# A transformer layer on eight cores: first layer norm with tokens on partitions, turned by TensorE or by DMA, and the first four V blocks run by weight tile

## The chip, the cores and the metric

The kernel runs as one program on all 8 cores of one Trainium2 chip. Each core takes 1,024 of the 8,192 tokens; the cores exchange nothing. The metric is the device time in microseconds of the slowest core.

## What is computed

One layer of a pre-norm transformer with 2,048 channels: an attention among the 16 heads of a token, then a feed-forward with 8,192 hidden channels of which the two largest of each four are kept.

```python
x = x + attn(layernorm(x))          # x: (1, 8192, 2048) f32
x = x + ffn(layernorm(x))

def layernorm(x):                   # eps 1e-5, no scale, no bias
    return (x - mean(x)) / sqrt(var(x) + eps)

def attn(x):
    q, k = split_qk(x @ Wq.T) * SCALE, split_qk(x @ Wk.T)   # 2 x 16 heads of 64
    v = x @ Wv.T                                            # 16 heads of 128
    att = softmax(q k^T over the heads of one token)
    out = (att[:H,:H] - lam * att[H:,H:]) @ v               # lam from lq1, lk1, lq2, lk2
    return rmsnorm(out) * (1 - LAM_INIT) @ Wo.T + bo

def ffn(x):
    h = silu(x @ w_gate) * (x @ w_up)
    return two_of_four(h) @ w_down
```

The change touches only how `layernorm(x)` of the first line is computed and how its result comes to lie with channels on partitions.

## The kernel before

**Tiling.** A core's 1,024 tokens are two halves, A and B, of 512 (`hf` 0 and 1), each of four blocks of 128 tokens (`b` 0 to 3 and 4 to 7). `act[hf]` holds a half's normalised activations in bf16 with channels on partitions, as 16 chunks of 128 channels by 512 tokens. TensorE's work is a list of dense blocks (`BLOCKS`): each is 16 matmuls 128x128 by 512 columns into one PSUM bank. The order is 16 V blocks, 16 Q, 16 K of half A; then Q and K of half B alternating, with the attention of half A between them; and so on to the down projection of half B. A Q, K, O, gate, up or down block uses one weight tile of 512 KB. V blocks come out with tokens on partitions: four V blocks (one per block of 128 tokens) share four weight tiles of 512 KB, each of which holds four of the 16 channel chunks.

**Order and queues.** Every engine's program is written out by hand along `BLOCKS`. SyncE loads constants, x and all weight tiles in one queue; the tiles go to eight slots `ws`, and a slot is loaded again when the last block that reads it has ended (L250 to L275). Blocks write the three banks `pd0` to `pd2` in turn, and block n waits until block n-3 has left its bank (`emptied`, L386). V, Q and K blocks leave through ScalarE: V to `vtk` (L499), from where POOL stores it to `vd` in HBM (L288); Q and K to `qA`, `kA` (L510). POOL's queue also loads x blocks 6 and 7 (L293), `kd` and `v` for the attention, and x of half B again, for the residual, into `x1B` (L315).

**First layer norm.** x is laid out by the host with channels on partitions (`x_d`). The blocks of half A are loaded straight into `x1A`, where they stay as the residual; blocks 4 to 7 go to two buffers `xsb`. For one block: VectorE casts x to bf16 (`ln1_cast`, L547); ScalarE squares it (`ln1_square`, L440); TensorE multiplies both by a matrix of 1/2048, 16 + 16 matmuls of 128 columns, which leaves mean and mean square of each token on all partitions (`ln1_sums`, L333, L336); ScalarE squares the mean (L446), VectorE takes the variance (L556), ScalarE takes Ln and Exp of it (L448, L452), and VectorE subtracts (L557) and multiplies into `act` (L561). Blocks 0 and 1 are summed ahead of dense block 0, blocks 2 and 3 behind dense blocks 0 and 1, and blocks 4 to 7 between Q blocks of half A, by the table `LN1_AT` (L65): cast and square at that Q block, sums one block later, and the rest two blocks later.

```python
LN1_AT = {4: AT["q", 0, 0] + 1, 5: AT["q", 0, 0] + 4, 6: AT["q", 0, 0] + 9, 7: AT["q", 0, 0] + 12}
```

Of the kernel before, what the change touches and what calls it, by code (L numbers as in the profile page):

```python
# [33 lines left out]
C_BO, C_PM, C_EPS, C_RMS, C_LQ = 0, 16, 18, 19, 24  # L34
# [69 lines left out]
def build_program():  # L104
# [3 lines left out]
    x_d = nc.dram_tensor("x", [8, 128, NCH * 128], F32, kind="ExternalInput").ap()  # L108
    wq_d = nc.dram_tensor("wq", [NCH, 128, DIM], BF16, kind="ExternalInput").ap()
# [7 lines left out]
    ones_d = nc.dram_tensor("ones", [128, 256], BF16, kind="ExternalInput").ap()  # L117
# [24 lines left out]
    xbb = [place("xbb%d" % k, 2048, BF16, at=at_b + 4096 * k) for k in range(2)]  # L142
    sqb = [place("sqb%d" % k, 2048, BF16, at=at_b + 8192 + 4096 * k) for k in range(2)]
    m2a = [place("m2a%d" % k, 128, F32, at=at_b + 16384 + 512 * k) for k in range(2)]
    vra = [place("vra%d" % k, 128, F32, at=at_b + 18432 + 512 * k) for k in range(2)]
    rsa = [place("rsa%d" % k, 128, BF16, at=at_b + 20480 + 256 * k) for k in range(2)]
# [30 lines left out]
    ones = place("ones_s", 256, BF16)  # L177
# [4 lines left out]
    cm = place("cm", 4, F32)  # L182

# [5 lines left out]
    def sem(name):  # L189
# [4 lines left out]
    xr_in = sem("x_residual_in")  # L194
# [3 lines left out]
    l1_cast, l1_sq, l1_mm, l1_m2 = sem("ln1_cast"), sem("ln1_square"), sem("ln1_sums"), sem("ln1_mean2")  # L198
    l1_var, l1_log, l1_rs, l1_cen, l1_ap = (sem("ln1_var"), sem("ln1_log"), sem("ln1_rstd"), sem("ln1_centred"),
                                            sem("ln1_applied"))  # L200
# [35 lines left out]
    def ln1_banks(b):  # L236
        if b % 2 == 0:
            return lg[:, 0:128], lg[:, 512:640]
        return po[0][:, 0:128], pm[:, 0:128]
# [4 lines left out]
    eps_col = cst[:, C_EPS:C_EPS + 1]  # L244
    rms_col = cst[:, C_RMS:C_RMS + 1]

    with nc.Block("main") as blk:
# [3 lines left out]
        def _(e):  # L251
# [6 lines left out]
            e.dma_start(cst[:, :], cst_d).then_inc(c_in, 16)  # L258
            e.dma_start(ones[:, :], ones_d).then_inc(c_in, 16)
            e.dma_start(xs_of(0), x_d[0]).then_inc(x_in[0], 16)  # L260
            for w in range(4):
                tile_in(w)
                if w < 3:
                    e.dma_start(xs_of(w + 1), x_d[w + 1]).then_inc(x_in[w + 1], 16)  # L264
            for w in range(4, 8):
                tile_in(w)
            for b in (4, 5):
                e.dma_start(xs_of(b), x_d[b]).then_inc(x_in[b], 16)
# [54 lines left out]
        def _(e):  # L323
# [506 lines left out]
```

## Time and profile before

| | us |
|---|---|
| median of 3 runs | 1846.75 (1846.57 to 1846.91) |
| the profiled execution, its own time | 1846.9 |
| its span, first to last instruction, core 0 | 1845.3 |
| the spans of the other cores | 1843.5 to 1844.5 |
| TensorE busy | 1810.3 (98%) |
| VectorE, ScalarE, POOL busy | 711.7, 363.0, 75.3 |
| moved by DMA | 308 MB, mean 167 GB/s |

The profile is of one execution, on the slowest core. Its own time is longer than its span by the 1.6 us around it. A busy time counts an engine's instructions from start to end; matmuls overlap, so the distance of their starts tells their cost, not their duration. "Idle before, releaser" is how long the engine had stood still and what its last wait was for.

### The profile page before, as it was taken

What the parts mean: (1) busy time and instruction counts of PE and PEld (TensorE: products, weight loads), DVE (VectorE), ACT (ScalarE), POOL (GpSimd) and SP (SyncE); (2) the same over time, 40 slices, a digit from 0 to 9 for tenths busy, and PEclk for the clock granted to TensorE, in tenths of its full rate; (3) what the DMA queues carried; (4) which work ended last, traced back from release to release, by engine and by line L of the source; (5) the groups of instructions that cost most, each with busy time, mean ns of one, the idle gap of its engine ahead of it and who ended that gap; (6) DMA issues with size and microseconds to landing.
All of it is one profiled execution on the core that took longest, in us unless ns stands there. A gap on an engine that the chain in (4) does not pass through costs nothing.

```text
span 1845.3 us, 25272 instructions; the slowest of 8 cores (1843.5 to 1845.3 us)
## 1 busy us (share of the span) xinstructions
PE 1810.3 (98%) x9461; PEld 844.3 (46%) x9640; DVE 711.7 (39%) x1068; ACT 363.0 (20%) x447; POOL 75.3 (4%) x124
## 2 busy tenths in 40 slices
PE   5999999999999999999999999999999999999999
PEld 3454444444444444444444444444444444444444
DVE  4030155354545453454243335443343143323411
ACT  3135566312322321221200001000000000000000
POOL 0100111002000000000000000100000000000000
PEclk9999999999999999999999999999999999999999
DMA  7564666456545445444744454644444444444445
GB/s 248 191 216 145 195 180 178 147 171 188 176 163 163 164 154 166 161 152 148 232 158 148 150 192 160 194 156 153 149 157 151 149 157 151 149 156 152 150 156 150
DMA packets 91221, 308.05 MB, mean 167 GB/s; under 512 B 10464, under 2 KB 18912, under 8 KB 89568
## 3 DMA queue, kind: packets, MB, share of 16 engines
q1 hardware_dynamic: 83328, 279.16, 46.8%
q0 software_dynamic: 7776, 27.27, 4.8%
q8 instruction: 80, 1.31, 0.3%
q14 instruction: 37, 0.30, 0.1%
HBM read 285.42 MB, written 12.58 MB: 161 GB/s over the span
## 4 chain that ended last, share of the span: by engine, by line
PE 96%; DVE 1%; DMA 1%; issue 1%; ACT 0%; SPq 0%; DVEq 0%; ACTq 0%
PE pd L411 88%; PE pd L401 6%; DMA ws<-wv 1%; PE lg L360 1%; PE po L371 0%; PE pm L379 0%; PE lg L333 0%; PE lg L336 0%; PE po L333 0%; PE pm L336 0%; ACT L474 0%; DVE xbb L557 0%; SPq L256 0%; SPq L264 0%; DVE mhl L668 0%
## 5 line engine op out<-in xcount | busy, mean ns | idle before, releaser
L411 PE MATMUL pd<-act,ws 128*128 128x512 bf16 x5507 | 1215.3, 379 | 8.1 <-issue 2.1
L411 PEld LDWEIGHTS pd<-act,ws 128*128 128x128 bf16 x5632 | 549.0, 98 | 656.6
L411 PE MATMUL pd<-hid,ws 128*128 128x512 bf16 x2006 | 442.7, 379 | 3.4 <-DVE x1A L737 0.7
L411 PEld LDWEIGHTS pd<-hid,ws 128*128 128x128 bf16 x2048 | 199.7, 98 | 242.6 <-issue 3.8
L727 DVE TENSOR_TENSOR hid<-gs,pd 128x512 bf16<-128x512 f32 x128 | 90.7, 708 | 481.1 <-PE pd L411 458.6
L524 ACT ACTIVATE gs<-pd 128x512 f32<-128x512 f32 x128 | 76.5, 598 | 768.9 <-PE pd L411 749.7
L401 PE MATMUL pd<-ws,act 128*128 128x512 bf16 x501 | 112.7, 381 | 6.3 <-DMA ws<-wv 4.5
L737 DVE TENSOR_TENSOR x1B<-x1B,pd 128x512 f32<-128x512 f32 x64 | 43.6, 687 | 152.2 <-PE pd L411 143.8
L737 DVE TENSOR_TENSOR x1A<-x1A,pd 128x512 f32<-128x512 f32 x64 | 44.2, 700 | 108.0 <-PE pd L411 105.1
L401 PEld LDWEIGHTS pd<-ws,act 128*128 128x128 bf16 x512 | 49.8, 98 | 65.4 <-issue 7.0
L645 DVE TENSOR_TENSOR act<-po,rso 128x512 bf16<-128x512 f32 x32 | 34.1, 1065 | 86.8 <-ACT rso L478 86.6
L610 DVE TENSOR_REDUCE amx<-lg 128x32 f32<-128x1024 f32 x16 | 19.8, 1240 | 71.2 <-PE lg L360 71.2
L524 ACT ACT_TABLE_LOAD x20 | 25.7, 1283 | 79.5 <-PE pd L411 76.6
L510 ACT ACTIVATE kB<-pd 128x512 bf16<-128x512 f32 x16 | 37.4, 2339 | 19.4 <-PE pd L411 19.4
L510 ACT ACTIVATE kA<-pd 128x512 bf16<-128x512 f32 x16 | 37.4, 2335 | 19.6 <-PE pd L411 19.6
L517 ACT ACTIVATE sq<-x1B 128x512 f32<-128x512 f32 x16 | 10.1, 632 | 125.7 <-DVE x1B L713 125.7
L499 ACT ACTIVATE vtk<-pd 128x512 bf16<-128x512 f32 x32 | 19.1, 596 | 74.9 <-PE pd L401 74.9
L556 DVE TENSOR_TENSOR vra<-lg,m2a 128x128 f32<-128x128 f32 x4 | 1.2, 292 | 78.1 <-ACT m2a L446 78.1
L470 ACT ACTIVATE sqo<-po 128x512 bf16<-128x512 f32 x32 | 20.2, 633 | 53.0 <-PE po L371 53.0
L464 ACT ACTIVATE ex<-lg 128x1024 bf16<-128x1024 f32 x16 | 16.4, 1025 | 69.9 <-DVE lg L614 69.8
L639 DVE STREAM_TRANSPOSE bd<-dm 32x256 bf16<-32x256 bf16 x64 | 27.9, 436 | 5.7 <-DVE dm L632 3.4
L474 ACT ACTIVATE pm<-pm,cst_s 128x512 f32<-128x512 f32 x32 | 25.3, 789 | 11.9 <-PE pm L379 11.8
(101 smaller groups left out, 767.7 us busy)
## 6 DMA issues: line engine op xcount, KB each, us to landing
ws<-wg SPq DMA_DIRECT2D x128, 512.0 KB, 3.4
ws<-wu SPq DMA_DIRECT2D x128, 512.0 KB, 3.4
ws<-wd SPq DMA_DIRECT2D x128, 512.0 KB, 3.4
ws<-wv SPq DMA_DIRECT2D x32, 512.0 KB, 4.2
ws<-wq SPq DMA_DIRECT2D x32, 512.0 KB, 4.5
ws<-wk SPq DMA_DIRECT2D x32, 512.0 KB, 3.4
ws<-wo SPq DMA_DIRECT2D x32, 512.0 KB, 3.8
x1A<-x SPq DMA_DIRECT2D x4, 1024.0 KB, 13.4
```

What stands on the lines that cost most here:

```text
L401: ins = e.matmul(bank[:, :], act[hf][:, tok:tok + 128], w_slot(w)[:, 512 * (c % 4):512 * (c % 4 + 1)], start=(c == 0), stop=(c == NCH - 1))
L411: ins = e.matmul(bank[:, :], w_slot(w)[:, 128 * c:128 * (c + 1)], rhs, start=(c == 0), stop=(c == NCH - 1))
L470: e.activation(sqo[:, :], po[k][:, :], AF.Square).then_inc(a_sq, 1)
L474: e.activation(pm[:, :], pm[:, :], AF.Ln, bias=eps_col).then_inc(a_log, 1)
L499: e.activation(vtk[evicted_v % 4][:, :], pd[n % 3][:, :], AF.Copy).then_inc(v_ev, 1)
L510: e.activation(dst, src, AF.Copy).then_inc(qk_ev, 1)
L524: e.activation(gs[gi % 2][:, :], pd[n % 3][:, :], AF.Silu).then_inc(silu, 1)
L610: e.tensor_reduce(amx[:, :], l3, AX.X, ALU.max).then_inc(a_mx, 1)
L639: e.transpose(bd[u % 2][rows, :].rearrange("p (g c) -> p g c", g=8)[:, :, 32 * tp:32 * tp + 32], dm[rows, :].rearrange("p (g c) -> p g c", ...
L645: e.tensor_tensor(act[u // 8][:, :].rearrange("p (h t) -> p h t", h=H)[:, :, t0:t0 + 32], po[k][:, :].rearrange("p (t h) -> p h t", h=H), ...
L727: e.tensor_tensor(hid_chunk(q, s), gs[gi % 2][:, :], bank[:, :], ALU.mult).then_inc(hid, 1)
L737: e.tensor_tensor(x1_chunk(hf, co), x1_chunk(hf, co), bank[:, :].rearrange("p (b t) -> p b t", b=4), ALU.add).then_inc(yad, 1)
```

## The change

1. x is also given with tokens on partitions (`xt_d`), and the first layer norm works on that. VectorE takes `bn_stats` of four pieces of 512 columns and `bn_aggr` (`ln1_stats`), ScalarE takes Ln and Exp of one column (`ln1_rstd`), and one `tensor_scalar` of VectorE writes the normalised block to `xn` in bf16 (`ln1_norm`). Cast, squares and sums are gone.
2. Half A is turned by TensorE: 16 transposes per block into two banks (`ln1_turn`; the identity stands in `ones`), which ScalarE evicts to `act` (`ln1_evict`).
3. Half B is turned by one DMA transpose per block, issued from ScalarE's queue (`ln1_turn_dma`). Statistics, root and transpose stand at `LN1_AT`, one block later and two blocks later.
4. The first four V blocks are run by weight tile (`first_values`): a piece is the four matmuls of one tile for one block, and the fourth block uses the bank `po0`.
5. The first x block is loaded in two halves, ahead of everything; constants are loaded after the first four weight tiles; x of half A is loaded again into `x1A` for the residual, by POOL at the first Q block, ahead of x blocks 6 and 7.

```diff
@@ sync @@
-            e.dma_start(cst[:, :], cst_d).then_inc(c_in, 16)
-            e.dma_start(ones[:, :], ones_d).then_inc(c_in, 16)
-            e.dma_start(xs_of(0), x_d[0]).then_inc(x_in[0], 16)
+            for k in range(2):
+                cols = slice(1024 * k, 1024 * (k + 1))
+                e.dma_start(xs_of(0)[:, cols], xt_d[0][:, cols]).then_inc((x_first, x_in[0])[k], 16)
+            e.dma_start(ones[:, :], ones_d).then_inc(o_in, 16)
+            e.dma_start(xs_of(1), xt_d[1]).then_inc(x_in[1], 16)
             for w in range(4):
                 tile_in(w)
-                if w < 3:
-                    e.dma_start(xs_of(w + 1), x_d[w + 1]).then_inc(x_in[w + 1], 16)
+                if w < 2:
+                    e.dma_start(xs_of(w + 2), xt_d[w + 2]).then_inc(x_in[w + 2], 16)
+            e.dma_start(cst[:, :], cst_d).then_inc(c_in, 16)
@@ gpsimd @@
+                if n == AT["q", 0, 0]:
+                    e.wait_ge(l1_nrm, 4)
+                    for b in range(4):
+                        e.dma_start(x1[0][:, 2048 * b:2048 * (b + 1)], x_d[b]).then_inc(xr_in[0], 16)
@@ tensor @@
+            def ln1_turn(b):
+                e.wait_ge(l1_nrm, b + 1)
+                for k in range(2):
+                    if b >= 2:
+                        e.wait_ge(l1_ev, 2 * (b - 2) + k + 1)
+                    for c in range(8):
+                        at = 128 * (8 * k + c)
+                        ins = e.transpose(turned(b, k)[:, 128 * c:128 * (c + 1)], xn[b % 2][:, at:at + 128],
+                                          ones[:, 256:384])
+                    ins.then_inc(l1_pt, 1)
+
+            def first_values(n, pieces):
+                for k in pieces:
+                    e.wait_ge(l1_ev, 2 * n + 1 + k // 2)
+                    e.wait_ge(w_in[k], 16)
+                    for c in range(4 * k, 4 * k + 4):
+                        tok = HALF * c + 128 * n
+                        ins = e.matmul(bank_of(n)[:, :], act[0][:, tok:tok + 128], ws[k][:, 512 * (c % 4):512 * (c % 4 + 1)],
+                                       start=(c == 0), stop=(c == NCH - 1))
+                    if k == 3:
+                        ins.then_inc(blk_mm, 1)
...
-            ln1_sums(0)
-            ln1_sums(1)
-            for n in range(NB):
+            e.wait_ge(o_in, 16)
+            ln1_turn(0)
+            first_values(0, (0,))
+            ln1_turn(1)
+            first_values(0, (1,))
+            first_values(1, (0, 1))
+            ln1_turn(2)
+            for n in range(2):
+                first_values(n, (2,))
+            first_values(2, (0, 1, 2))
+            first_values(0, (3,))
+            ln1_turn(3)
+            for n in (1, 2):
+                first_values(n, (3,))
+            first_values(3, range(4))
+            for n in range(4, NB):
                 dense(n)
-                if n < 2:
-                    ln1_sums(n + 2)
-                for b in (4, 5, 6, 7):
-                    if n == LN1_AT[b] + 1:
-                        ln1_sums(b)
@@ scalar @@
+            def ln1_rstd(b):
+                e.wait_ge(l1_mv, b + 1)
...
+                e.activation(lrs[b % 2][:, :], lmv[b % 2][:, 1:2], AF.Ln, bias=eps_col).then_inc(l1_log, 1)
+                e.wait_ge(l1_log, b + 1)
+                e.activation(lrs[b % 2][:, :], lrs[b % 2][:, :], AF.Exp, scale=-0.5).then_inc(l1_rs, 1)
+
+            def ln1_evict(b):
+                for k in range(2):
+                    e.wait_ge(l1_pt, 2 * b + k + 1)
+                    e.activation(act_block(b)[:, 8 * k:8 * (k + 1)],
+                                 turned(b, k).rearrange("p (c t) -> p c t", c=8), AF.Copy).then_inc(l1_ev, 1)
+
+            def ln1_turn_dma(b):
+                e.wait_ge(l1_nrm, b + 1)
+                e.dma_start_transpose(act_block(b), xn[b % 2][:, :]).then_inc(l1_in[b], 16)
...
+            for b in range(4):
+                ln1_rstd(b)
+                ln1_evict(b)
@@ vector @@
+            def ln1_stats(b):
...
+                    e.bn_stats(lst[b % 2][:, 6 * k:6 * k + 6], xs_of(b)[:, 512 * k:512 * (k + 1)]).then_inc(l1_st, 1)
+                e.wait_ge(l1_st, 4 * (b + 1))
+                e.bn_aggr(lmv[b % 2][:, :], lst[b % 2][:, :]).then_inc(l1_mv, 1)
+
+            def ln1_norm(b):
+                e.wait_ge(l1_mv, b + 1)
+                e.wait_ge(l1_rs, b + 1)
...
+                if b >= 6:
+                    e.wait_ge(l1_in[b - 2], 16)
+                e.tensor_scalar(xn[b % 2][:, :], xs_of(b), lmv[b % 2][:, 0:1], lrs[b % 2][:, :],
+                                ALU.subtract, ALU.mult).then_inc(l1_nrm, 1)
...
+            for b in range(4):
+                ln1_stats(b)
+                ln1_norm(b)
+            e.wait_ge(c_in, 16)
```

**TensorE at the start.** Before, the sums of a block (`xbb` and `sqb` are its cast and its squares) stand ahead of whole V blocks, each of which reads four weight tiles (ws_65 to ws_68) in turn:

```order
L333 MATMUL lg<-xbb_53,ones_s 128x128 x16
L336 MATMUL lg<-sqb_55,ones_s 128x128 x16
L333 MATMUL po<-xbb_54,ones_s 128x128 x16
L336 MATMUL pm<-sqb_56,ones_s 128x128 x16
L401 MATMUL pd<-ws_65,act_43 128x512 x4
L401 MATMUL pd<-ws_66,act_43 128x512 x4
L401 MATMUL pd<-ws_67,act_43 128x512 x4
L401 MATMUL pd<-ws_68,act_43 128x512 x4
```

In the changed kernel the same stretch reads (`xn` is a normalised block, the rows of `ones_s,xn` are transposes, ws_63 to ws_66 are weight tiles 0 to 3):

```order
1 L348 MATMUL lg<-ones_s,xn_53 128x128 x16
2 L359 MATMUL pd<-ws_63,act_43 128x512 x4
3 L348 MATMUL po<-ones_s,xn_54 128x128 x8
4 L348 MATMUL pm<-ones_s,xn_54 128x128 x8
5 L359 MATMUL pd<-ws_64,act_43 128x512 x4
6 L359 MATMUL pd<-ws_63,act_43 128x512 x4
7 L359 MATMUL pd<-ws_64,act_43 128x512 x4
8 L348 MATMUL lg<-ones_s,xn_53 128x128 x16
9 L359 MATMUL pd<-ws_65,act_43 128x512 x8
10 L359 MATMUL pd<-ws_63,act_43 128x512 x4
11 L359 MATMUL pd<-ws_64,act_43 128x512 x4
12 L359 MATMUL pd<-ws_65,act_43 128x512 x4
```

TensorE's first twelve matmuls on V now need tiles 0 and 1 alone; tile 3 is first needed by the piece behind the last of these rows.

**ScalarE in the Q blocks of half A.** Before, around x block 4 (`sqb` squares, `m2a`, `vra`, `rsa` the roots):

```order
34 L510 ACTIVATE qA<-pd 128x2x256 x2
35 L440 ACTIVATE sqb_55<-xsb_79 128x2048
36 L510 ACTIVATE qA<-pd 128x2x256 x2
37 L446 ACTIVATE m2a_57<-lg 128x128
38 L448 ACTIVATE vra_59<-vra_59,cst_s 128x128
39 L452 ACTIVATE rsa_61<-vra_59 128x128
```

And in the changed kernel:

```order
33 L535 ACTIVATE qA<-pd 128x2x256 x3
34 L471 ACTIVATE lrs_59<-lmv_57,epst 128x1
35 L473 ACTIVATE lrs_59<-lrs_59 128x1
36 L535 ACTIVATE qA<-pd 128x2x256
37 L483 DMA_TRANSPOSE act_44<-xn_53 128x16x128
38 L535 ACTIVATE qA<-pd 128x2x256 x2
```

The square is gone, and a DMA transpose is issued between the evictions of two Q blocks; this comes four times.

**POOL's queue at the same place.** The loads of `x1A` are new and stand ahead of those of x blocks 6 and 7 (`xsb`):

```order
23 L300 DMA vd<-vtk_76 128x512
24 L326 DMA x1A<-x 128x2048 x4
25 L305 DMA xsb_77<-xt 128x2048
26 L305 DMA xsb_78<-xt 128x2048
27 L313 DMA kd_61<-kA 128x1024
```

Before, the rows of `xsb` followed the last row of `vd` directly.

## Rows read from the trace of the kernel before

**Rows 1.** The page: TensorE's busy tenths in 40 slices.

```profile
PE   5999999999999999999999999999999999999999
```

**Rows 2.** TensorE's waits from 43 us to the end, largest group: total, times, longest.

```profile
PE pd L411 <- issue: 2.4, 15, 0.2
```

**Rows 3.** TensorE's timeline: start, us, what [idle before, released by].

```profile
12.69 1.86 PE L333 MATMUL lg<-xbb,ones_s 128*128 128x128 bf16 x16 [12.69 <-ACT sqb L440]
...
16.77 1.05 PE L333 MATMUL po<-xbb,ones_s 128*128 128x128 bf16 x16 [0.69 <-ACT sqb L440]
...
21.25 2.54 PE L401 MATMUL pd<-ws,act 128*128 128x512 bf16 x11 [2.53 <-DMA ws<-wv]
25.79 1.70 PE L401 MATMUL pd<-ws,act 128*128 128x512 bf16 x4 [2.00 <-DMA ws<-wv]
27.28 1.91 PE L333 MATMUL lg<-xbb,ones_s 128*128 128x128 bf16 x16
...
40.23 21.96 PE L401 MATMUL pd<-ws,act 128*128 128x512 bf16 x99 [1.28 <-DVE act L561]
```

**Rows 4.** Busy times by stretch; the clock is the column behind POOL.

```profile
25.50:28.90 3.40, 3.11 (x20) 2.20 (x21) 1.63 (x2) 0.96 (x1) 0.00 (x0) 0.57 1.06 358
```

**Rows 5.** ScalarE's timeline: the squares of x blocks 0 to 3, V3.

```profile
9.34 1.28 ACT L440 ACT_TABLE_LOAD   x1 [9.34 <-DMA x1A<-x]
...
14.72 1.91 ACT L440 ACTIVATE sqb<-x1A 128x2048 bf16<-128x2048 f32 x1 [2.17 <-DMA x1A<-x]
...
19.43 1.91 ACT L440 ACTIVATE sqb<-x1A 128x2048 bf16<-128x2048 f32 x1 [1.34 <-DMA x1A<-x]
...
24.55 1.91 ACT L440 ACTIVATE sqb<-x1A 128x2048 bf16<-128x2048 f32 x1 [1.25 <-DMA x1A<-x]
...
43.94 0.60 ACT L499 ACTIVATE vtk<-pd 128x512 bf16<-128x512 f32 x1 [4.30 <-PE pd L401]
```

**Rows 6.** A stretch (last: DMA share, GB/s), slices of 1.5 us, SyncE's issues of five tiles.

```profile
19.40:36.00 16.60, 12.69 (x98) 8.16 (x101) 11.01 (x9) 6.55 (x11) 0.69 (x1) 0.90 0.98 336
```

```profile
GB/s 0 133 94 251 341 344 303 322 317 339 330 314 374 303 333 292 371 360 344 374 328 360 328 292 79 0 87 87 0 16 309 350 352 366 178 104 3 87 0 5
```

```profile
6.28 5.20 SPq L256 DMA_DIRECT2D ws<-wv  x5
```

**Rows 7.** Groups by line: busy us, mean ns of one.

```profile
L547 DVE CAST xbb<-x1A 128x2048 bf16<-128x2048 f32 x4 | 4.9, 1227 | 13.7 <-DMA x1A<-x 13.5
L557 DVE TENSOR_TENSOR xbb<-x1A,po 128x2048 bf16<-128x2048 f32 x2 | 4.6, 2278 | 0.0
L610 DVE TENSOR_REDUCE amx<-lg 128x32 f32<-128x1024 f32 x16 | 19.8, 1240 | 71.2 <-PE lg L360 71.2
L737 DVE TENSOR_TENSOR x1A<-x1A,pd 128x512 f32<-128x512 f32 x64 | 44.2, 700 | 108.0 <-PE pd L411 105.1
L556 DVE TENSOR_TENSOR vra<-lg,m2a 128x128 f32<-128x128 f32 x4 | 1.2, 292 | 78.1 <-ACT m2a L446 78.1
L464 ACT ACTIVATE ex<-lg 128x1024 bf16<-128x1024 f32 x16 | 16.4, 1025 | 69.9 <-DVE lg L614 69.8
```

**Rows 8.** POOL's timeline: one of the stores of V in a steady stretch.

```profile
86.56 0.54 POOL L288 DMA_DIRECT2D vd<-vtk  x1 [2.91 <-ACT vtk L499]
```

**Rows 9.** ScalarE's evictions of the Q blocks on either side of the sums.

```profile
95.74 0.60 ACT L510 ACTIVATE qA<-pd 128x512 bf16<-128x512 f32 x1 [1.06 <-PE pd L411]
...
100.98 0.60 ACT L510 ACTIVATE qA<-pd 128x512 bf16<-128x512 f32 x1 [4.64 <-PE pd L411]
```

**Rows 10.** The four loads of `x1B`; TensorE's waits from 870 to 900 us.

```profile
DMA to landing us min/median/max: 7.4/13.9/20.4
```

```profile
PE pd L411 <- issue: 0.2, 1, 0.2
```

**Rows 11.** The page's DMA issues: KB each, median us to landing.

```profile
ws<-wk SPq DMA_DIRECT2D x32, 512.0 KB, 3.4
...
v<-vd POOLq DMA_DIRECT2D x16, 256.0 KB, 5.1
```

More of the change, by code:

```diff
@@ L141, in build_program @@
     x1 = [place("x1A", NCH * HALF, F32), place("x1B", NCH * HALF, F32, at=at_b)]
[L142 to L146, printed above, removed]
+    xn = [place("xn%d" % k, 2048, BF16, at=at_b + 4096 * k) for k in range(2)]
+    lst = [place("lst%d" % k, 24, F32, at=at_b + 8192 + 128 * k) for k in range(2)]
+    lmv = [place("lmv%d" % k, 2, F32, at=at_b + 8448 + 32 * k) for k in range(2)]
+    lrs = [place("lrs%d" % k, 1, F32, at=at_b + 8512 + 32 * k) for k in range(2)]
     kd = [place("kd%d" % k, 2048, BF16) for k in range(2)]
@@ L176, in build_program @@
     cst = place("cst_s", C_ALL, F32)
-    ones = place("ones_s", 256, BF16)
+    ones = place("ones_s", 384, BF16)
     lpr = place("lpr", 128, F32)
@@ L182, in build_program @@
     cm = place("cm", 4, F32)
+    epst = place("epst", 1, F32)
+    first = place("first", 1, F32)
     pd = [stk.enter_context(nc.psum_tensor("pd%d" % k, [128, 512], F32)) for k in range(3)]
@@ L323, in _ @@
         def _(e):
-            def ln1_sums(b):
-                mean, ex2 = ln1_banks(b)
-                if b == 0:
-                    e.wait_ge(c_in, 32)
-                e.wait_ge(l1_cast, b + 1)
-                e.wait_ge(l1_sq, b + 1)
-                if b >= 2:
-                    e.wait_ge(l1_ap, b - 1)
-                for c in range(NCH):
-                    e.matmul(mean, ones[:, 0:128], xbb[b % 2][:, 128 * c:128 * (c + 1)],
-                             start=(c == 0), stop=(c == NCH - 1))
-                for c in range(NCH):
-                    ins = e.matmul(ex2, ones[:, 0:128], sqb[b % 2][:, 128 * c:128 * (c + 1)],
-                                   start=(c == 0), stop=(c == NCH - 1))
-                ins.then_inc(l1_mm, 1)
+            def ln1_turn(b):
[18 more added lines that the diff above has]
+                        ins.then_inc(blk_mm, 1)
             def ln2_sums(hf):
@@ L382, in dense @@
                 kind, hf, i = BLOCKS[n]
-                bank = pd[n % 3]
+                bank = bank_of(n)
                 tiles = TILE_OF[n]
@@ L388, in dense @@
                     e.wait_ge(a_ap, 16 * (hf + 1))
-                if kind in "vq" and (kind == "v" and i < 4 and hf == 0):
-                    e.wait_ge(l1_ap, i + 1)
-                if kind == "q" and i == 0:
-                    e.wait_ge(l1_ap, 4 * (hf + 1))
+                if kind == "q" and i == 0 and hf == 1:
+                    for b in range(4, 8):
+                        e.wait_ge(l1_in[b], 16)
                 if kind == "d" and i % 16 == 0:
@@ L792, in _prep_inputs @@
     cst[:, C_PM + 1] = par == 1
-    cst[:, C_EPS] = EPS
     cst[:, C_RMS] = RMS_BIAS
```

129 lines of the change are left out of this document (50 added, 79 removed).

## The prediction, made before the changed kernel was run

> **What bounds the kernel now.** I read the page first: all but the first of TensorE's 40 slices read 9 [rows 1]. What the slices cannot tell is whether idle time is left, so I read its waits from 43 us to the end: the largest group is 2.4 us, in 1,800 us [rows 2]. Everything after the first four V blocks is therefore TensorE's own work, and a microsecond taken out of it, or out of the start, comes off the end. The start is another regime. In TensorE's timeline [rows 3] the reader sees 12.7 us without work, then column sums at half speed, 2.53 us and 2.00 us of waiting for weight tiles, and continuous work only from 40.23 us. Block V3 is evicted from 43.94 us [rows 5], so it ends near 43.7 us, though the four V blocks are only 4 x 3.45 = 13.8 us of matmuls (3.45 us is one store of V and POOL's wait for the next, 0.54 + 2.91 [rows 8]). So there are two places to gain: these 43.7 us, and the column sums of half B, which stand between dense blocks.
>
> The start is fed by one DMA queue that moves 336 GB/s [rows 6]. The x blocks land, as ScalarE's squares show, at 9.3, 14.7, 19.4 and 24.6 us [rows 5], and the last weight tile releases TensorE at 25.8 us [rows 3].
>
> **Half B's sums (removed).** For each of blocks 4 to 7 TensorE did 32 matmuls of 128 columns: between the evictions of two Q blocks with sums in between lie 5.24 us (95.74 to 100.98 us) instead of 3.45, so 1.8 us [rows 9]. Four times 1.8 is **7.2 us**, all on the path, since nothing waits there. Nothing takes their place on TensorE: the change turns these blocks by DMA.
>
> **Where the first four blocks end now.** I follow each resource in turn.
>
> Landing times. cst no longer stands ahead of x. By bytes: x0 has 0.21 MB less ahead of its end (0.6 us at 0.336 MB/us), x1 to x3 have 0.64 MB less (1.9 us), since one weight tile also moves behind each. From [rows 5]: x0 8.7, x1 12.8, x2 17.5, x3 22.7 us. Weight tile 1 stands right behind x2, 0.52 MB or 1.6 us later: 19.1 us. Tile 2 stands behind x3 (about 24 us), tile 3 at about 25.4 us, as before, because 6.4 MB are ahead of it instead of 6.5.
>
> VectorE's chain. The trace has no statistics instruction; it is bounded by half of the 1.24 us of the 1024-column reduction below and 0.70 us of a 128x512 tensor_tensor above [rows 7]. I take 0.62, since it also only reads 512 columns: 2.5 us a block, 0.25 us for the aggregate (the smallest VectorE row here has 0.29), 0.6 us for ScalarE's Ln and Exp of one column with their hand-overs. The normalising pass reads f32 from SBUF and one column of scalars: between the cast's 1.23 and the tensor_tensor's 2.28 us [rows 7]; it is nearest the cast, which also has one full operand, so 1.23. A block takes 4.6 us, less than the 4.8 us between two landings, so the normalised blocks come at 13, 17.4, 22.1 and 27.4 us.
>
> ScalarE. It evicts each transposed bank, 128x1024 to bf16: 1.03 us as `ex` [rows 7], two per block. The reciprocal root of block b+1 is queued behind the evictions of block b, which wait for TensorE; block 3's root is thereby ready at 26.8 us and its normalising ends near 28.0 us, still before TensorE asks for it below.
>
> TensorE. 16 transposes of 128 columns: 0.9 us at the higher level and 1.7 us at the lower, as 16 sums (1.05 and 1.91 us, of which some 0.2 overlap what follows) [rows 3]. A piece (four matmuls of one weight tile) takes 0.86 us, a quarter of 3.45, or 1.70 us at the lower clock [rows 3]. Block 0 is turned by 14.7 us, piece (0,0) runs to about 16.5, block 1 is turned by 19.1 and its first bank evicted by 19.3. From there I find no wait: pieces (0,1), (1,0), (1,1) reach past 22 us, where block 2 is normalised; tile 2 is in by the time block 2 is turned; tile 3 is in long before piece (0,3); block 3 is normalised before it is asked for. So from 19.3 us on: 15 pieces x 0.863 = 12.9 us, two turns 1.8 us, and something for the clock. In the trace of before the clock went from 2.4 to 1.2 GHz after the engine had stood still for 2.53 and 2.00 us in quick succession, and the low stretch, at a mean granted clock of 0.57 [rows 4], cost 1.7 us (four matmuls in 1.70 instead of 0.86 us, 16 sums in 1.91 instead of 1.05). The changed start also stands still in between, so I take 1.7 us once. Sum: 19.3 + 12.9 + 1.8 + 1.7 = **35.7 us** instead of 43.7, **8.0 us** less. Its ends: no low stretch and tile 1 at 18.3 us gives 33.0 us (gain 10.7); tile 1 at 20.5 and two low stretches give 38.6 us (gain 5.1).
>
> Cover for it: block 4 needs tiles 4 to 7. 8.6 MB stand ahead of their end now; before, 10.7 MB were in by about 36 us, where the busy slices end [rows 6], so they land by about 30 us, 5 us before they are asked for. Were that cover gone, block 4 would wait for them at this rate. The bank of block 4 is emptied by ScalarE after block 3's evictions, about 34 us. The lambda steps, now behind block 3, are needed only by the attention.
>
> **What is added behind it.** (a) x is read a second time for the residual: four POOL DMAs of 1 MB at the first Q block. The same loads exist for half B: they landed in 7.4 to 20.4 us beside the weight stream and TensorE waited for no transfer [rows 10]. I cost it at nothing; it covers itself with eight weight slots. But x6 and x7 are queued behind it on POOL. From first to last the four landed 4.3 us apart, so x6, a fifth MB, lands about 25 us after the first Q block's start, or 31 with the transposes beside it, and ScalarE asks for its statistics after the eleventh, 38 us after it; each block there is 3.45 us and ScalarE works 0.60 us in it [rows 9], and three banks let it be 6 us late. (b) Four DMA transposes of 512 KB. Nothing like them is in the trace. From below, 3.4 us as a weight tile [rows 11]; from above, the load of v from `vd`, 256 KB in pieces of 256 bytes in 5.1 us, so 10.2 us for 512 KB [rows 11]. I take 5 us, nearer the contiguous tile, since reads are long rows and only the writes are scattered. Block 7's is issued after Q block 14 and its reader is 18 blocks later, 62 us; even 10.2 us are hidden, unless the engines have nothing left for the weights (a rival). By the Trainium skill ("DMA: Bandwidth & Descriptors", Latency and other measured facts) a transposing DMA with a strided middle dimension moves 261 GB/s; that is an estimate of 2.0 us each, and by it the sum would be the same. No row here shows it. (c) Issuing them costs ScalarE time; SyncE's plain ones take about 1 us each when five stand in a full queue [rows 6]. Cost 0, up to about 6 us each.
>
> **Sum.** 8.0 + 7.2 = 15.2 us. The profiled execution took 1846.9 us (span 1845.3 us and 1.6 us around it) and would become 1831.7; the median of the runs is 0.15 us lower, so **1831.6 us**. Ends: 10.7 + 7.3 = 18.0 gives 1828.7, 5.1 + 7.0 = 12.1 gives 1834.6.
>
> **Rivals.**
> R1, the clock stays low through the start. Transposes, evictions and hand-overs leave TensorE short rests, and the low stretch goes on until block 4: from 19.3 us all at 1.70 and 1.7 us, 25.5 + 3.4 = 28.9, an end at 48.2 us, 4.5 us later than before; with half B's gain the kernel takes 1844.1 us, which no measurement of this kernel could well tell from no change (about 0.2%, 3.7 us). Against it: in the trace 128-column matmuls did raise the clock, 16 of them in 1.86 us at first and in 1.05 us 4 us later [rows 3]. The Trainium skill ("TensorE: Matmul & The Clock Gate", Part 4: PE-mode transpose) says that transposes don't count as activity as matmuls do; with 64 transposes against 256 matmuls that bites only if the pieces are far apart. A partial form ends near 1836. Chance 6%.
> R2, the weight stream falls behind: residual (4 MB), x6, x7 and the transposes together with 152 GB/s of weights (0.52 MB in 3.45 us) press on 336 GB/s in Q blocks 3 to 10. For it: three queues share what two shared at the loads of `x1B` [rows 10]. If each transpose takes 10.2 us of all engines, 20 us are lost in that stretch, and the slots cover about 14: up to 6 us back, 1838. Chance 7%.
> R3, VectorE's chain is slower (the normalising at 2.28 us and statistics at 1 us): 7.1 us a block, block 3 normalised at 37, V3 ends near 43: only half B's gain, 1839. Chance 5%.
> R4, the other side: issuing a transpose holds ScalarE. Evictions of Q stop for that time; the three banks cover 6 us, the rest is TensorE's, four times. It decides from 6 + 15.2 / 4 = 10 us per issue. At 12 us, somewhat above the 10.2 us upper bound of the whole transfer, 4 x 6 = 24 us are lost: 1855.6 us. Against it: the slowest issues of the trace are those 5.20 us for five [rows 6]. Chance 3%.
>
> **Numbers.** The forecast has 79%, R1 to R4 have 6, 7, 5 and 3. The range takes the forecast's ends, 1828.7 to 1834.6, and reaches to R2 and the partial R1: 1827.5 to 1838. Faster by over 0.2% (under 1843.1 us): forecast, R2, R3 and a third of R1, 93%. Within 0.2%: the rest of R1, 4%. Slower: 3%.
>
> **What would show it.** The last piece of V3 should end at 34 to 38 us; from 19 us TensorE should rest less than 1 us; statistics near 0.62 us, normalising near 1.23; the transposed banks' evictions near 1.0; no sums in Q blocks 2 to 15 and no waits of TensorE there; x6 in before ScalarE asks. I am wrong if TensorE waits for DMA or ScalarE between 75 and 150 us, or if the low clock outlasts 25 us.

## The result, and the profile after

The changed kernel takes 1849.9 us (median of 14 runs) against 1847.2 us of the kernel before on the same chips (17 runs): a ratio of 1.0017, 95% interval 1.0009 to 1.0024. The forecast was 15 us less than before. Runs in which one die ran at a lower clock, five and two here, are left out here and below. A ratio compares means, so it can differ a little from that of two medians. The profiled execution took 1849.2 us, with a span of 1847.7 us on core 5.

Both gains that were forecast are there, and one wait takes them back. TensorE's waits over the whole span (us in total, times, longest):

```profile
PE pd L434 <- ACT qA L535: 14.0, 1, 14.0
PE lg L348 <- DVE xn L589: 13.5, 1, 13.5
PE po L348 <- DVE xn L589: 0.9, 1, 0.9
PE pd L434 <- DVE x1A L760: 0.7, 2, 0.4
PE pd L359 <- ACT act L478: 0.5, 1, 0.5
PE pd L359 <- DMA ws<-wv: 0.5, 1, 0.5
```

The first line has no counterpart in [rows 2]: one wait of 14.0 us, for ScalarE to evict a Q block. The second is the wait for the first normalised block, in the place of the 12.69 us of [rows 3]. After those 13.5 us no wait of the start reaches 1 us. TensorE's timeline (start, us, what):

```profile
13.53 1.87 PE L348 MATMUL lg<-ones_s,xn 128*128 128x128 bf16 x16 [13.53 <-DVE xn L589]
15.92 1.86 PE L359 MATMUL pd<-ws,act 128*128 128x512 bf16 x4 [0.52 <-ACT act L478]
...
20.99 3.48 PE L359 MATMUL pd<-ws,act 128*128 128x512 bf16 x12 [0.47 <-DMA ws<-wv]
24.31 1.06 PE L348 MATMUL lg<-ones_s,xn 128*128 128x128 bf16 x16
25.20 5.34 PE L359 MATMUL pd<-ws,act 128*128 128x512 bf16 x24
...
33.00 3.62 PE L359 MATMUL po<-ws,act 128*128 128x512 bf16 x16
36.46 41.60 PE L424 MATMUL pd<-ws,act 128*128 128x512 bf16 x192
```

The first four V blocks end at 36.5 us; before, V3's eviction began at 43.94 [rows 5], now at 36.72. What ScalarE does in the Q blocks is in its timeline:

```profile
92.04 1.60 ACTq L483 DMA_TRANSPOSE act<-xn  x1
...
102.33 0.60 ACT L535 ACTIVATE qA<-pd 128x512 bf16<-128x512 f32 x1 [2.38 <-PE pd L434]
102.40 23.24 ACTq L483 DMA_TRANSPOSE act<-xn  x1
125.74 1.58 ACT L535 ACTIVATE qA<-pd 128x512 bf16<-128x512 f32 x3 [22.81 <-issue]
...
136.35 3.73 ACTq L483 DMA_TRANSPOSE act<-xn  x1
...
146.71 3.88 ACTq L483 DMA_TRANSPOSE act<-xn  x1
...
153.54 2.34 ACT L535 ACTIVATE kA<-pd 128x512 bf16<-128x512 f32 x1 [2.26 <-PE pd L434]
```

The second transpose keeps ScalarE at its issue for 23.24 us. TensorE fills its three banks, stands still for 14.00 us, and starts again at the lower clock. Three stretches of the windows view (the clock, the DMA share and GB/s are the last three columns):

```profile
102.50:112.00 9.50, 9.50 (x46) 4.30 (x44) 0.00 (x0) 0.43 (x1) 0.06 (x1) 1.00 0.99 316
112.00:126.00 14.00, 0.59 (x3) 0.10 (x1) 2.74 (x5) 0.26 (x1) 0.00 (x0) 0.60 1.05 342
126.60:131.00 4.40, 4.40 (x11) 1.61 (x12) 0.00 (x0) 0.71 (x2) 0.00 (x0) 0.50 0.14 32
```

The ledger, by evictions on ScalarE. V3: 36.72 against 43.94, 7.2 us earlier. First K block: 153.54 against 151.30 us, 2.2 us later, so the Q blocks lost 9.5 us: 14.0 of waiting, some 2.6 of low clock (the clock reads 0.50 from 126.6 until about 131.7 us, and such a stretch does half the work), less 7.2 for the sums that are gone. From there the two kernels keep the distance to within 0.2 us: the spans end 2.4 us apart.

How slowly a transpose moves meanwhile is in the DMA view. From 103 to 110 us (queue: packets, MB, share of 16 engines; q0 is POOL's queue with x, q1 SyncE's with the weights, q10 ScalarE's with the transposes):

```profile
q0 software_dynamic: 195, 1.47, 65.7%
q1 hardware_dynamic: 193, 0.66, 30.0%
q10 hardware_dynamic: 193, 0.05, 3.1%
```

The three queues get the same number of packets; on the other seven cores, too, all three counts of this stretch lie between 189 and 201. POOL's average 7.5 KB, SyncE's 3.4 KB, the transposes' 256 bytes, and one transpose has about 2,080 of them (8,320 in q10 for the four). This is the rule of the Trainium skill ("DMA: Bandwidth & Descriptors", Queues, rings and completion order) that a DMA engine goes round its queues packet by packet; the trace agrees, with 195, 193 and 193. At that rate a transpose would take over 70 us. It ends because the other queues run dry. POOL's has nothing left from 118 us. SyncE, whose slots come free only as TensorE works, issues no weight tile from 114 us on, and its queue is empty from about 124.4 us. The same view from 120 to 126 us:

```profile
q1 hardware_dynamic: 444, 1.58, 66.0%
q10 hardware_dynamic: 2032, 0.51, 43.0%
```

Inside it, the two queues still keep step until 124 us (101 and 98 packets from 123 to 124 us); alone, from 125 to 127 us, q10 moves 1,072 and then 1,134 packets per us, 266 and 290 GB/s. The second issue ends at 125.64 us, just then. The landings of the four, from issue:

```profile
DMA to landing us min/median/max: 7.6/16.4/33.9
```

The longest is the first transpose's, which landed at 125.9 us; the second took 25.3 us and landed at 127.7 us.

### The profile page after: what moved, and what is told of

It reads as the page before. It is cut to its first block, busy times and chain, and to the rows that moved or that the text cites. A ratio compares the mean times of both kernels' runs of the same rounds, so it can differ in the third digit from the quotient of the medians.

```text
span 1847.7 us, 25072 instructions; the slowest of 8 cores (1844.0 to 1847.7 us)
## 1 busy us (share of the span) xinstructions
PE 1813.5 (98%) x9448; PEld 833.5 (45%) x9448; DVE 705.3 (38%) x1084; ACT 352.3 (19%) x440; POOL 77.0 (4%) x129
## 3 DMA queue, kind: packets, MB, share of 16 engines
q10 hardware_dynamic: 8320, 2.10, 0.6%
## 4 chain that ended last, share of the span: by engine, by line
PE 96%; ACTq 1%; DVE 1%; DMA 1%; issue 0%; ACT 0%; SPq 0%; DVEq 0%
PE pd L434 88%; PE pd L424 5%; ACTq L483 1%; PE lg L384 1%; DMA ws<-wv 1%; PE pd L359 1%; PE po L395 0%; PE pm L403 0%; PE po L359 0%; ACT L505 0%; DVE mwin L697 0%; DVE mabs L694 0%; DVE mhl L704 0%; DVE mhl L696 0%; DVE mhl L695 0%
## 5 line engine op out<-in xcount | busy, mean ns | idle before, releaser
L434 PE MATMUL pd<-act,ws 128*128 128x512 bf16 x5632 | 1229.0, 380 | 14.0 <-ACT qA L535 14.0
L424 PE MATMUL pd<-ws,act 128*128 128x512 bf16 x448 | 98.3, 379 | 0.0
L673 DVE TENSOR_TENSOR act<-po,rso 128x512 bf16<-128x512 f32 x32 | 34.3, 1072 | 87.1 <-ACT rso L509 86.9
L424 PEld LDWEIGHTS pd<-ws,act 128*128 128x128 bf16 x448 | 43.7, 98 | 52.2
L589 DVE TENSOR_SCALAR xn<-xsb,lmv,lrs 128x2048 bf16<-128x2048 f32 x4 | 5.4, 1347 | 81.9 <-ACT lrs L473 81.9
L505 ACT ACTIVATE pm<-pm,epst 128x512 f32<-128x512 f32 x32 | 25.3, 790 | 12.2 <-PE pm L403 12.1
```

Of the source, the lines that this page charges most:

```text
L424: ins = e.matmul(bank[:, :], act[hf][:, tok:tok + 128], w_slot(w)[:, 512 * (c % 4):512 * (c % 4 + 1)], start=(c == 0), stop=(c == NCH - 1))
L434: ins = e.matmul(bank[:, :], w_slot(w)[:, 128 * c:128 * (c + 1)], rhs, start=(c == 0), stop=(c == NCH - 1))
L505: e.activation(pm[:, :], pm[:, :], AF.Ln, bias=eps_col).then_inc(a_log, 1)
L673: e.tensor_tensor(act[u // 8][:, :].rearrange("p (h t) -> p h t", h=H)[:, :, t0:t0 + 32], po[k][:, :].rearrange("p (t h) -> p h t", h=H), ...
```

## The experiments

Theories, after the trace. **A**: a transpose's small packets are starved by large ones, ScalarE is held at the issue meanwhile, and through the evictions TensorE. **B**: transposing is slow in itself. **C**: the backlog of transfers stops TensorE by late weights or x. All ratios are to the kernel before, run beside them. The slowest of eight cores gives the time, and the cores turned out to differ, so spans of cores are given too.

**The residual's read moved (e1_res_late).**

```diff
-                if n == AT["q", 0, 0]:
+                if n == AT["k", 0, 0]:
                     e.wait_ge(l1_nrm, 4)
```

> The second read of x for the residual (4 MB on POOL's queue) is moved from the first Q block to the first K block, behind the transposes. Theory A (a transpose is held at its issue on ScalarE because its own queue drains slowly while the residual's and the weights' large packets share the engines): every issue takes 1.5 to 4 us, the 14.0 us wait of TensorE and the low clock behind it go (16.6 us), and the kernel takes 0.992 of before (1833 us). Theory B (a second transpose can't be issued before the first has ended, and the transposer is slow whatever else runs): issues of over 10 us remain and less than half of the 14.0 us goes. Theory C (the backlog in itself, late weights or late x6, stops TensorE): as A in time, but the issues stay long.

Measured: 1873.1 us, ratio 1.0114 (1.0073 to 1.0155), worse than the change. My edit did not do what I wrote: POOL waits for nothing between x7's issue and this place, so the four loads went out at 103.07 us, right behind x7 and with the second transpose, which held ScalarE 30.46 us on core 1 (18.89 to 30.46 us on the eight cores) while TensorE waited 21.2 us. It speaks for A and against any view in which the place in the program is the place in time.

**Plain copies instead of transposes (e2_plain_copy).** Half B is not turned in it.

```diff
-                e.dma_start_transpose(act_block(b), xn[b % 2][:, :]).then_inc(l1_in[b], 16)
+                e.dma_start(act_block(b), xn[b % 2][:, :].rearrange("p (c t) -> p c t", c=NCH)).then_inc(l1_in[b], 16)
```

> Half B's four transposing DMAs are replaced by plain copies of the same shape from the same queue, also in pieces of 256 bytes, so half B's activations are not turned (part of the computation left out: the turn of half B). Theory A: what counts is a queue of 256-byte packets beside queues of 4 to 8 KB packets, so the copy is held too: one issue of 10 to 25 us, a wait of TensorE of 5 to 15 us on ScalarE, time 0.995 to 1.002 of before. Theory B: only the transposing is slow, so all issues are under 2 us, no wait, 0.992 of before.

Measured: ratio 0.998 (0.997 to 0.999). ScalarE's issues of the first two copies on core 2:

```profile
93.62 0.67 ACTq L483 DMA_DIRECT2D act<-xn  x1
...
103.98 17.89 ACTq L483 DMA_DIRECT2D act<-xn  x1
```

TensorE waited 8.6 us. The second copy, which transposes nothing, is held for 17.89 us (16.3 to 17.9 us on the eight cores), and from 104 to 111 us its queue gets 184 packets beside 188 of POOL's and 176 of SyncE's. So B falls: most of the hold comes with pieces of 256 bytes beside a saturated stream. The transposes are still the slower: 22 to 24 us by core instead of 16 to 18, and 3.6 to 5.1 us instead of 0.60 us for the third and fourth.

**SyncE issues the transposes (e3_issue_sp).** The residual stays early.

```diff
             for w in range(8, len(TILES)):
+                for b in range(4, 8):
+                    if TILES[w - NSLOT][3] == LN1_AT[b] + 3:
+                        e.wait_ge(l1_nrm, b + 1)
+                        e.dma_start_transpose(act_block(b), xn[b % 2][:, :]).then_inc(l1_in[b], 16)
                 tile_in(w)
```

> The four transposes are issued by SyncE, between its weight tiles, instead of by ScalarE; the residual stays at the first Q block. Theory A: SyncE is held for 10 to 25 us instead of ScalarE; the Q evictions go on, and TensorE waits only if weight tiles run out, 0 to 8 us on DMA or none; ratio to before 0.992 to 0.997. Theory C: the wait of TensorE stays near 14 us, now for weight tiles. Theory B: as A, with one long issue for each pair.

Measured: 1835.4 us, ratio 0.9934 (0.9917 to 0.995). On core 0:

```profile
92.54 24.85 SPq L284 DMA_TRANSPOSE act<-xn  x1
...
119.09 5.42 SPq L284 DMA_TRANSPOSE act<-xn  x1
```

```profile
PE pd L438 <- DMA ws<-wq: 2.5, 1, 2.5
```

The hold has moved to SyncE, as long as before, and costs 2.5 us of a late weight tile in the place of 14.0 us: the eight weight slots cover nearly all of it, and on four cores, with holds of 19.4 to 21.3 us, TensorE does not wait at all. C falls as the cause of the 14 us. What is held is now the first transpose (19.4 to 24.9 us by core), which on ScalarE took 1.6 to 2.2 us; SyncE's queue already had weight tiles in it.

**Half B turned by TensorE (e4_all_tensor).**

```diff
-                        ln1_turn_dma(b)
+                        ln1_evict(b)
...
+                for b in (4, 5, 6, 7):
+                    if n == LN1_AT[b] + 2:
+                        ln1_turn(b)
```

> Half B is turned by TensorE like half A (16 transposes of 128 columns and two evictions per block, at the Q blocks where the DMA transposes stood); the residual stays at the first Q block. Theories A and B: the wait of 14.0 us and the low clock go, TensorE gets 4 x 0.9 us of transposes: 14.5 - 3.6 = 10.9 us less than before, ratio 0.994. Theory C (the backlog of residual, x6, x7 and weights in itself): a wait of 5 us or more remains in the Q blocks, on DMA or on x6's statistics, ratio 0.997 or more.

Measured: 1837.3 us, ratio 0.994 (0.992 to 0.996), and no single wait of TensorE of 0.5 us or more behind the start. All transfers of the change but the transposes are still there, residual included.

**The residual gated (e5_res_gated).**

```diff
+                for b in range(4):
+                    if n == AT["k", 0, 4 * b]:
+                        e.wait_ge(qk_ev, 16 + 4 * b + 1)
+                        e.dma_start(x1[0][:, 2048 * b:2048 * (b + 1)], x_d[b]).then_inc(xr_in[0], 16)
```

> The first try at moving the residual's read only moved it to 103 us, into the second transpose, because POOL's program has no wait there. Now each of the four 1 MB loads waits for the eviction of a K block (the first, fifth, ninth and thirteenth), so the Q blocks hold only the weights, x6, x7 and the transposes. Theory A (the transposes' 256-byte packets get one turn for each 4 to 8 KB packet of the other queues, and ScalarE is held at the second transpose because its queue has no room for two): the second issue falls from 23 us to at most 8 us, TensorE waits for ScalarE at most 1 us in the Q blocks, the clock stays high, and 14 to 16.6 us come back: ratio to before 0.9925 (1833 to 1835 us). Theory B (the issue is slow whatever shares the engines): an issue of over 12 us and a wait of over 5 us remain, ratio over 0.995.

Measured: 1844.4 us, ratio 0.9999 (0.9981 to 1.0017). Only part came back, and on some cores only; theory A's second issue of at most 8 us came on one core of eight. This is the gated kernel on which the runs below are built. In the profiled execution the second issue took 7.39 to 14.65 us by core, and the spans 1830.7 to 1840.0 us; over all runs a core's span was between 1829.4 and 1855.5 us. So x6 and x7 beside the weights are enough to hold ScalarE. Where the first issue is short, TensorE's wait is the second issue less 9.2 us, on every core and in every kernel. Issue and wait, gated kernel: 7.39, none; 13.50, 4.3; 14.65, 5.4; changed kernel: 23.24, 14.0; e1: 30.46, 21.2.

**Two of four loads early (e6_res_half_early).** The first two loads as in the change, the other two gated as above.

> Two of the four residual loads stay at the first Q block, the other two wait for the ninth and thirteenth K block. Theory A: the two loads are done some 11 us earlier than the four were, before or shortly after the second transpose is issued; the backlog of 2 MB less is 6.3 us at 336 GB/s, so the second issue falls from 23 us to about 15, and TensorE's wait from 14 us to between 3 and 9; ratio between that of the fully gated kernel and 0.998. Theory B: the wait is unchanged.

Measured: ratio 1.0045 (1.0031 to 1.0059), slower than with all four early. On six cores the second issue is shorter, 17.7 to 21.4 us against 21.8 to 24.3 us in the changed kernel, which is the direction of A but half its size; on two it is longer, 27.2 and 32.1 us, and with its wait of 22.9 us one of these sets the time. The backlog in bytes is no measure of the hold, and why two cores are worse off these traces don't tell.

**Whole V blocks (e7_whole_blocks).** On the gated kernel.

```diff
             ln1_turn(0)
-            first_values(0, (0,))
             ln1_turn(1)
...
+            first_values(0, range(4))
+            ln1_turn(2)
+            first_values(1, range(4))
+            ln1_turn(3)
+            first_values(2, range(4))
             first_values(3, range(4))
```

> On the gated kernel, the first four V blocks are run whole, one after the other, as before (turns 0 and 1, V0, turn 2, V1, turn 3, V2, V3). V0 then waits for weight tile 3, in at about 25.4 us. If weight tiles arriving bound the start, V3 ends at 39 to 41 us instead of 36.5, and the kernel is 2.5 to 4.5 us slower than the gated one. If x and the statistics bound the start, the two are equal within 1 us.

Measured: the fifth V block starts at 38.4 to 41.0 us on the eight cores, mean 39.5, against 34.8 to 37.8, mean 36.2, in the gated kernel. The lowest span of a core is 1833.0 us against 1829.4 us of the gated kernel: running by weight tile is worth 3.3 us by the start and 3.6 us by the span. (The kernels' times, ratio 1.0031 (1.0014 to 1.0048), carry the holds of ScalarE on top.) TensorE's waits for tiles 2 and 3 are back:

```profile
24.41 1.02 PE L359 MATMUL pd<-ws,act 128*128 128x512 bf16 x4 [0.81 <-DMA ws<-wv]
26.38 1.02 PE L359 MATMUL pd<-ws,act 128*128 128x512 bf16 x4 [0.95 <-DMA ws<-wv]
```

**The clock raised ahead (e8_warm).** On the gated kernel.

```diff
+            for _ in range(36):
+                e.matmul(pm[:, :], bd[0][:, 0:128], bd[0][:, 512:1024], start=True, stop=True)
             e.wait_ge(o_in, 16)
```

> On the gated kernel, TensorE does 36 matmuls of 512 columns of zeros into a bank that nobody reads, from about 3 us on, until the first block is normalised. If the low clock of the first turns and pieces costs time, the clock is high from 13.5 us on, pieces take 0.86 us from the start, and V3 ends 1 to 2 us earlier than in the gated kernel; if weight tiles and x bound the start up to 21 us, less than 0.7 us is gained. If zeros don't raise the clock, nothing changes.

Measured: ratio 0.9994 (0.9977 to 1.0012), lowest span of a core 1829.4 us in both. The fifth V block, which is free of the later holds, starts at 36.2 us in the mean of the eight cores, as in the gated kernel: nothing is gained. Zeros do raise the clock, as the first turn takes 1.05 us instead of 1.87, but TensorE then only waits longer for block 1:

```profile
13.60 1.05 PE L348 MATMUL lg<-ones_s,xn 128*128 128x128 bf16 x16
...
18.49 1.01 PE L348 MATMUL po<-ones_s,xn 128*128 128x128 bf16 x8 [1.88 <-DVE xn L592]
```

**Both remedies (e9_sp_gated).** The diffs of e3 and e5 together.

> Both edits that helped: the transposes are issued by SyncE between its weight tiles, and the residual's loads wait for K blocks. With the gated residual alone, ScalarE was still held 7 to 15 us at the second transpose, and only the cores with under 9.2 us stayed free of a wait (1829.4 to 1831 us spans). If being held on ScalarE is all that is left, every core comes to 1829 to 1833 us and the kernel to 1832 to 1835 us, ratio 0.992; if a held SyncE makes weight tiles late instead, a wait of TensorE on a weight tile of 2 us or more stays on several cores, and the ratio is over 0.994.

Measured: 1833.3 us, ratio 0.9926 (0.9914 to 0.9939), spans of 1829.5 to 1831.2 us on the eight cores, no wait for a weight tile. SyncE's first two issues took 6.2 to 10.4 us each. With the next one this is the fastest version, 14 us under the kernel before.

**x6 and x7 behind the transposes (e10_x_after).** On the gated kernel, ScalarE issues.

```diff
                         e.wait_ge(l1_nrm, b - 1)
+                        e.wait_ge(l1_in[5], 16)
                         e.dma_start(xs_of(b), xt_d[b]).then_inc(x_in[b], 16)
```

> On the gated kernel (ScalarE issues), POOL's loads of x6 and x7 wait until transpose 5 has landed, so that transposes 4 and 5 share the engines with the weight stream alone. Theory A (packets of 256 bytes get one turn for each large packet of a busy queue): with x6 and x7 out of the way the second issue is under 9.2 us on every core, no wait of TensorE on ScalarE of over 1 us, spans 1829 to 1833 us, time 1831 to 1835 us, ratio 0.992. Rival D (the weight stream alone starves a transpose, or the queue simply can't take two transposes within 10 us): issues of 10 to 15 us stay on most cores, as in the gated kernel, ratio 0.997 or more.

Measured: ratio 0.9929 (0.9911 to 0.9947), two runs at 1833.6 and 1833.9 us, spans of 1829.2 to 1832.4 us. No issue on any core is above 5.8 us:

```profile
92.33 1.47 ACTq L484 DMA_TRANSPOSE act<-xn  x1
...
102.69 3.97 ACTq L484 DMA_TRANSPOSE act<-xn  x1
```

Same engine, same queue, same four transposes, same weights beside them: with no large x transfer in flight the hold is gone. This is the test that A had to pass. The weights and the transposes alone leave the engines room: from 102 to 108 us (core 3) 2,025 packets of transposes pass beside 173 of the weights.

**Transposes further apart (e11_spaced).** On the gated kernel.

```diff
-LN1_AT = {4: AT["q", 0, 0] + 1, 5: AT["q", 0, 0] + 4, 6: AT["q", 0, 0] + 9, 7: AT["q", 0, 0] + 12}
+LN1_AT = {4: AT["q", 0, 0] + 1, 5: AT["q", 0, 0] + 8, 6: AT["q", 0, 0] + 13, 7: AT["q", 0, 0] + 20}
```

> On the gated kernel, the statistics of blocks 5, 6 and 7 stand at the 9th, 14th and 21st block of Q and K instead of the 5th, 10th and 13th, so 24 us instead of 10 lie between the first two transposes; the residual's loads wait for the 9th, 11th, 13th and 15th K block. If ScalarE is held because the queue has no room for a second transpose while the first drains, every issue is now under 5 us and TensorE does not wait for ScalarE: spans 1829 to 1831 us on all cores, 1831 to 1833 us in all, ratio 0.992. If a transpose's issue is long because of what shares the engines at that moment, whether or not another is in flight, an issue of 10 us or more stays where x6 or x7 is being loaded.

Measured: two runs, at 1838.6 and 1842.0 us, spans of 1830.4 to 1837.1 us in the profile. The second issue on core 1, with the load of x7 ahead of it:

```profile
91.92 1.46 ACTq L483 DMA_TRANSPOSE act<-xn  x1
115.74 0.54 POOL L305 DMA_DIRECT2D xsb<-xt  x1 [23.60 <-DVE xn L589]
116.10 9.91 ACTq L483 DMA_TRANSPOSE act<-xn  x1
```

No transpose on this core took over 18.4 us to land, so the first was in by 110.3 us, and the second was held 9.91 us all the same. That the queue has no room for two is therefore not the whole reason. TensorE waited at most 0.8 us for ScalarE, but the kernel did not come to 1831 to 1833 us. On every core TensorE waits 1.0 to 2.6 us at the attention's start for the load of `kd`, which POOL issues at 193.46 us on core 6, 3.5 us after the last load of the residual, 1 MB. Those loads were moved with the transposes, so this wait may be theirs; no run separates the two.

**One transpose more (e12_extra_first).** On the gated kernel; VectorE also waits for the extra transpose before it writes that buffer again.

```diff
+                if n == AT["v", 0, 8]:
+                    e.wait_ge(l1_nrm, 4)
+                    e.dma_start_transpose(act_block(7), xn[0][:, :]).then_inc(l1_x, 16)
```

> On the gated kernel, one more transpose of 512 KB is issued by ScalarE at the ninth V block, where the DMA is calm, into a place that transpose 7 writes later. So far the first transpose of every kernel was issued in 1.4 to 2.2 us, even beside the load of x6, and every later one took 3.1 us or more even with nothing in flight. If only the first of all is short (it finds an empty queue), the extra one takes 1.4 us, and transpose 4, now the second, is issued beside the load of x6 in 6 to 12 us; ScalarE may then be held twice and the kernel takes 0.995 to 1.003 of before. If an issue is short whenever nothing is in flight and nothing large shares the engines yet, the extra one and transpose 4 are both under 2.5 us and all else stays as in the gated kernel.

Measured: ratio 1.0041 (1.0024 to 1.0059). All five issues on core 0:

```profile
53.53 1.57 ACTq L556 DMA_TRANSPOSE act<-xn  x1
91.46 9.41 ACTq L484 DMA_TRANSPOSE act<-xn  x1
104.13 16.92 ACTq L484 DMA_TRANSPOSE act<-xn  x1
132.07 5.00 ACTq L484 DMA_TRANSPOSE act<-xn  x1
142.43 1.33 ACTq L484 DMA_TRANSPOSE act<-xn  x1
```

Transpose 4, short as the first in every kernel where ScalarE issues, takes 9.41 us as the second (6.7 to 13.8 us by core), so the short issue belongs to the first of ScalarE's queue and not to block 4. The fifth is short again on six cores (1.33 to 1.38 us), but takes 5.30 and 8.10 us on cores 1 and 3, so being the first is not the only way to a short issue.

## Why the prediction was wrong, step by step

- **What bounds the kernel**: right. Past the start TensorE's work is the time; the 14 us came straight off the end.
- **Half B's sums, 7.2 us**: borne out by the ledger, in which the Q blocks lose 9.5 us with 16.6 us of stall and low clock in them, so 7.1 us were gained. Turned on TensorE instead, the four blocks cost about 4 us: the cores' spans are 1833.1 to 1835.9 us in the all-TensorE kernel and 1829.0 to 1832.0 us in e9.
- **The start, V3's end at 35.7 us, 8.0 us less**: 36.5 us and 7.2 us on core 5, 34.9 to 36.6 over the cores. The term was mis-sized by 0.8 us, and that it came so near is in part luck, as two errors nearly cancel. The sum let TensorE work without a wait from 19.3 us on; tile 1 released it only at 20.99 us, 1.7 us later. And the sum had 1.7 us for one low stretch; the three pieces from 20.99 to 24.31 us took 3.32 us instead of 2.6, so the low clock cost 0.7 us. Also, the normalised blocks came at 13.4, 18.5, 23.9 and 29.0 us, 0.4 to 1.8 us later than reckoned: the way over ScalarE and back costs 0.8 to 1.0 us and not 0.6, x2 landed at 18.8 us and not 17.5, and the normalising took 1.35 us instead of 1.23. The statistics took 0.62 us each, as taken.
- **(a) The residual costs nothing; x6 lands 25 to 31 us after the first Q block**: wrong in what it leaves out. x6 landed at 112.2 us, 34 us after the first Q block's start, 3 us past that range but in time, and TensorE waited for no weight tile behind the start; the median landing of the Q tiles went from 4.5 to 6.2 us, and the transposes starved. I had weighed the load by its bytes and asked only whether large transfers delay each other.
- **(b) A transpose lands in 5 us, 10.2 at most**: wrong under load, where the first took 33.9 us and the second 25.3; nearest to right on a calm queue, where the shortest landing of a core was 5.5 to 6.8 us (e10). The upper bound came from 256-byte pieces that ran without a saturated stream beside them. The 261 GB/s that the Trainium skill states ("DMA: Bandwidth & Descriptors", Latency and other measured facts) would make it an estimate of 2.0 us of transfer. With that the trace agrees where the transposes have the engines alone, with 266 and 290 GB/s from 125 to 127 us; it is the wait for the other queues that the 5 us left out.
- **(c) Issuing costs nothing, up to 6 us each**: this is the step that failed, and it broke the forecast. The second issue lasted 23.24 us and cost 14.0 us of waiting and 2.6 us of low clock. The wait began at 112.6 us, in the stretch from 75 to 150 us that the prediction had named as the sign of being wrong. From the second on, an issue lasts nearly as long as the transfer: the second landed 2.1 us after its issue ended. I took a long issue for the instruction's own work, and looked only at SyncE's rows, which issue large packets.
- **The cover of 6 us**: 9.2 to 9.3 us, by thirty pairs of a second issue and a wait, on the cores of the changed kernel, e1, e5 and e6.
- **R4, the rival on the other side, 3%**: the mechanism that came, with one long issue in the place of four. It deserved more, since its two ingredients, a queue beside a saturated one and an in-order engine that feeds the bound one, were both in the text, under R2 and (a).
- **R1**: no. Whether transposes raise the clock less than matmuls do could not be told: TensorE's third turn, at 24.3 us, took 1.06 us and not 1.87, with 32 transposes among its work so far but matmuls between them. (The granted clock reads 1.00 in the whole start, also where 16 transposes took 1.87 us, so the speed there is read from such times.) And e8 shows that the clock is not what bounds the start. But the low stretch behind the stall, which cost 2.6 us, belongs in every price of a long wait. **R2**, late weights: none in the changed kernel, 2.5 us at most in e3, 1.4 us on one core of e8. (Its sum takes 20 us as lost to four transposes of 10.2 us, which would be 40.8 us; the rows do not give the 20.) **R3**: no.

Settled: the hold of ScalarE costs the gain (e3, e4), the large x transfers beside the transposes cause the hold (e10), and it is not the transposing as such (e2). Open: why the first issue on ScalarE is always short, what makes a later one last nearly as long as the transfer even with nothing else in its queue, and why the cores differ by up to 25 us in the gated kernel, when they run the same program on data of the same size. Whether other cores' traffic to the same memory does it was not tried.

## What to carry to other kernels

Ask of each DMA not only its bytes but its packet size, and what shares the engines then: a queue of 256-byte packets beside one of 8 KB gets a thirtieth of the bytes. Issue such transfers from an engine on which nobody waits (here SyncE, whose eight slots of lead covered holds of up to 21.3 us), or gate all the large ones behind them; either alone recovers most of 16 us here (e3, e10), while gating the residual alone did not (e5). A gate must be a semaphore, since a place further down a queue that never waits is no later in time. And when the metric is the slowest of eight cores, look at all of them: in the gated kernel the hold was free on the luckiest core, at 7.39 us, and the unluckiest core set the time.

## What the runs showed of the hardware

- Three DMA queues with work each got the same number of packets (195, 193, 193 in 7 us; 189 to 201 on all cores), whatever their size.
- A DMA transpose of 512 KB from one SBUF tile to another is about 2,080 packets of 256 bytes. Alone on the engines, transposes moved 1,072 and 1,134 of them per us, 266 and 290 GB/s. On ScalarE the issue took 1.4 to 2.2 us for the first of a kernel, 3.1 to 5.8 us for later ones on a calm queue (e10 and the last of e11), and up to 32 us beside large transfers; the fifth of e12 was short again on six cores, at 1.33 to 1.38 us. On SyncE the first took 19.4 to 24.9 us in e3 and 6.2 to 10.4 us in e9. A plain copy in the same pieces was issued in 0.67 us as the first, 16.3 to 17.9 us as the second, and 0.60 us as the third and fourth.
- `bn_stats` of 512 f32 columns takes 0.62 us (four in a row 2.47 us), `bn_aggr` 0.26 us, and `tensor_scalar` with two per-partition scalars, 128x2048 f32 to bf16, 1.35 us against the cast's 1.23.
- Zeros raise TensorE's clock too: after 36 matmuls on zeros 16 transposes took 1.05 us instead of 1.87.
